# A token decoder layer: two additions of squares placed behind the output weights' low part, one token sum placed at the end of its FFN slot

### Which function is being tuned?

```python
h = W[x] + 2.0 * (lora_A.T[x] @ lora_B.T)                      # 2048 x 512
n = layernorm(h)
q, k, v = split(silu(n @ w_qkv.T))                            # 16 heads x 128
o = scan over blocks of tokens: (q*decay) @ kv + (q @ k.T * decay) @ v
o = norm_w * o * rsqrt(mean(o*o) + 1e-6)                      # mean over all 2048 columns
h = h + (sigmoid(n @ w_gate.T) * o) @ w_out.T
n = layernorm(h)
out = h + (silu(n @ wg.T) * (n @ wu.T)) @ wd.T                # hidden size 2048
```

### What does the change do?

The second addition of squares (`add_squares(p, 1)`) of the last slot of each attention half is left out there. GpSimd does it in the next slot (slot 16, the first of the second half, and the first FFN slot), behind `low_ow` and ahead of `unit_sums`. In the first half's FFN slot 12, VectorE does the third token sum behind the last `o_low` of the slot instead of behind `add_x21`.

```diff
@@ GpSimd, slot
                 if not isinstance(c.s, int) or c.s >= 2:
                     low_ow(pp.s)
                 if isinstance(c.s, int) and c.s == HEADS:
+                    add_squares(pp, 1)
                     unit_sums(n)
@@
-                if not c.first:
+                if not c.first and renew is None:
                     add_squares(p, 1)
@@ GpSimd, f_slot
                 if not third:
                     low_ow(c.s - 2 if c.first or c.second else c.s - 1)
                 if c.first:
+                    add_squares(Slot(2 * PAIRS - 1, 0, 1), 1)
                     unit_sums(c.unit + 1)
@@ VectorE, f_slot
                 add_x21(u, qq[:, 0, :])
-                if static and half == 0 and j == 12:
-                    x_sum_of(3, 3)
                 if carried is carry_chunk:
                     o_low(c.s - 1, 1)
@@
                 if gen is None:
                     o_low(c.s, 0)
                     o_low(c.s, 1)
+                if static and half == 0 and j == 12:
+                    x_sum_of(3, 3)
```

### What did one profiled run look like?

The page is one execution under the profiler, slowest core; times in us unless marked ns, Lnnn a source line. Parts: engine busy times, 40 slices in busy tenths (PEclk is TensorE's granted clock), DMA queues, the critical chain, the costliest instruction groups (busy, mean ns, idle before and its releaser), DMA issues.

```text
span 1604.5 us, 24997 instructions
## 1 busy us (share of the span) xinstructions
PE 1579.8 (98%) x8000; PEld 1325.4 (83%) x8000; DVE 1086.4 (68%) x1716; ACT 740.5 (46%) x1265; POOL 1001.5 (62%) x1005
## 2 busy tenths in 40 slices
PE   6999999999999999999999999999999999999998
PEld 4877888888888888888888888888778877888887
DVE  6616126566666666666677656677998888787777
ACT  5565344544444446445544653563434444333332
POOL 4004047666766677887677766778776679655552
PEclk9999999999999999999999999999999999999999
DMA  6556522222211121221213212214121111411111
GB/s 196 171 168 193 163 87 76 59 62 60 68 60 56 60 72 62 100 75 60 89 52 97 63 59 63 70 53 145 46 99 53 60 40 46 164 52 49 49 59 65
DMA packets 97406, 133.41 MB, mean 83 GB/s; under 512 B 6145, under 2 KB 45057, under 8 KB 97329
## 3 DMA queue, kind: packets, MB, share of 16 engines
q1 hardware_dynamic: 95472, 127.05, 25.2%
q0 software_dynamic: 1280, 4.33, 0.9%
q10 hardware_dynamic: 576, 1.05, 0.2%
HBM read 100.93 MB, written 31.47 MB: 83 GB/s over the span
## 4 chain that ended last, share of the span: by engine, by line
PE 89%; DVE 5%; POOL 3%; issue 1%; ACT 1%; DMA 1%; ACTq 0%; POOLq 0%; DVEq 0%
PE bank_b L1508 7%; PE bank_b L1510 7%; PE bank_b L1509 7%; PE bank_a L1508 5%; PE bank_a L1510 5%; PE bank_a L1509 5%; PE bank_c L1510 4%; PE bank_c L1508 4%; PE bank_c L1509 4%; PE bank_st L1657 3%; PE bank_st L1509 3%; PE bank_st L1510 2%; PE bank_st L1508 2%; PE bank_kv L1508 2%; PE bank_kv L1509 2%; PE bank_kv L1510 2%
## 5 line engine op out<-in xcount | busy, mean ns | idle before, releaser
L493 POOL TENSOR_TENSOR w_lo<-wsum,w_hi 128x512 fp32r<-128x512 f32 x160 | 215.6, 1348 | 113.9 <-ACT w_hi L766 73.3
L493 POOL TENSOR_TENSOR w_lo<-wraw,w_hi 128x512 fp32r<-128x512 f32 (+1 forms) x160 | 166.6, 1052 | 55.3 <-ACT w_hi L771 33.5
L499 POOL TENSOR_TENSOR wsum<-wraw 128x256 f32<-128x256 f32 x80 | 60.2, 753 | 216.3 <-DMA wraw<-attn_w 157.2
L1508 PE MATMUL bank_b<-xs_hi,w_hi 128*128 128x512 f32 x448 | 175.6, 392 | 1.7 <-DVE u L1272 1.6
L1510 PE MATMUL bank_b<-xs_hi,w_lo 128*128 128x512 f32 x448 | 175.0, 391 | 0.0
L1509 PE MATMUL bank_b<-xs_lo,w_hi 128*128 128x512 f32 x448 | 174.7, 390 | 0.0
L882 ACT CAST o_hi<-o 128x512 fp32r<-128x512 f32 x128 | 78.9, 617 | 141.4 <-DVE o L1421 99.9
L1304 DVE TENSOR_TENSOR o_lo<-o,o_hi 128x512 fp32r<-128x512 f32 x128 | 131.1, 1034 | 1.9 <-ACT o_hi L882 1.4
L766 ACT CAST w_hi<-wsum 128x512 fp32r<-128x512 f32 x80 | 49.8, 623 | 177.7 <-POOL wsum L493 90.5
L493 POOL TENSOR_TENSOR ow_lo<-ow_raw,ow_hi 128x512 fp32r<-128x512 f32 x63 | 89.4, 1419 | 48.2 <-ACT ow_hi L788 48.2
L1508 PE MATMUL bank_c<-xs_hi,w_hi 128*128 128x512 f32 x288 | 112.3, 390 | 0.1
(11 more groups left out here) (345 smaller groups left out, 4534.4 us busy)
## 6 DMA issues: line engine op xcount, KB each, us to landing
wraw<-attn_w SPq DMA_DIRECT2D x48, 512.0 KB, 3.8
v_store<-v_out SPq DMA_DIRECT2D x64, 256.0 KB, 2.3
v_toks<-v_store SPq DMA_DIRECT2D x32, 512.0 KB, 3.6
wraw<-ffn_w SPq DMA_DIRECT2D x32, 512.0 KB, 3.7
ow_raw<-wo SPq DMA_DIRECT2D x32, 256.0 KB, 2.6
ow_raw<-wd SPq DMA_DIRECT2D x32, 256.0 KB, 2.6
v_raw<-v_w SPq DMA_DIRECT2D x28, 256.0 KB, 3.8
tab<-t_store SPq DMA_DIRECT2D x32, 128.5 KB, 3.1
```

The costliest lines, as they stand in the source:

```text
L493: return nc.gpsimd.tensor_tensor(to, x, y, ALU.subtract)
L499: nc.gpsimd.tensor_tensor(wsum[:, 2, :], wraw[:, 1, 0:256], wraw[:, 1, 256:512], ALU.add).then_inc(w_sum, 1)
L1508: nc.tensor.matmul(to, w[0], x[0], start=start, stop=False, skip_group_check=True)
```

### What were the times without the change?

| what | value |
|---|---|
| time, median of 3 runs | 1607.54 us (1605.81 to 1607.61) |
| profiled execution, its own time | 1606.29 us |
| its span | 1604.5 us |
| TensorE busy | 1579.8 us (98%), 8000 matmuls |
| VectorE / ScalarE / GpSimd busy | 1086.4 / 740.5 / 1001.5 us |
| chain that ended last, by engine | TensorE 89%, VectorE 5%, GpSimd 3% |
| TensorE's waits for the output weights' low part | 1.8 us in 3 |
| TensorE's waits for VectorE's additions into `acc` | 1.7 us in 2 |
| TensorE's waits for VectorE's `u` | 1.6 us in 4 |
| from start to start of two successive 512-column matmuls | 0.23 us |
| granted TensorE clock | 1.0 |

### What was expected?

TensorE, busy 98% of the span, was taken to bound the kernel, so only stalls could be won. Squares 1.5 plus token sum 0.7 gave 2.2 us off 1607.5, so 1605.3 us, range 1603.2 to 1607.4.

### What happened to the run time?

The kernel needs nearly the same time, 0.17% more.

| | before | after |
|---|---|---|
| time, median of 20 runs | 1606.90 us | 1609.92 us |
| lowest and highest | 1605.49 and 1608.27 us | 1606.35 and 1611.49 us |
| ratio | | 1.0017 (95%: 1.0010 to 1.0023) |
| profiled execution, own time / span | 1606.29 / 1604.5 us | 1607.61 / 1605.8 us |
| TensorE's waits for `ow_lo` | 1.8 us in 3 | 0.2 us in 1 |

The change made the kernel 3.0 us slower, 0.17%; 1605.3 us, 2.2 us faster, had been forecast, and the measured time lies outside the stated range of 1603.2 to 1607.4 us.

What follows compares the result with a forecast made beforehand.

Steps and rivals of the forecast that it cites:

- The squares: Last slot of each attention half: GpSimd's squares behind the output weights' low part end two TensorE waits; gain 1.4 us, up to 1.7.
- The sum, slot 12: FFN slot 12: moving VectorE's 1.70 us token sum to the slot's end frees TensorE's 1.22 us stall before the output additions.
- The step that failed: End of slot 12: VectorE's total work is unchanged, so u2 stays at 1307.4; TensorE loses 0.3 to 0.8 us again.
- The slack: Product needing u2: began near 1308.3, u2 ended at 1307.4, leaving 0.9 us before TensorE's earlier arrival costs time.
- The way to slower: Slot 12's end: VectorE slows beside GpSimd, two chunks' products each wait over 1 us; 1608.5 us; over 0.2% slower: 0.06.
- the likeliest one: Whole kernel: both gains hold, 2.2 us off 1607.5, giving 1605.3 us, 0.14% faster; within 0.2%: 0.72.

### Why was the prediction wrong?

**The main cause.** The move of the token sum to the end of FFN slot 12 makes the whole slowdown: alone it gave 1609.77 us against 1606.72, as the full change gave 1609.92 against 1606.90. The two operations of VectorE that now run ahead of `u2` beside GpSimd's, the pair of `o_lo` and the sum, wait for GpSimd. The move takes a stall of 1.2 us away in slot 12 and makes one of 2.6 us in slot 13, where TensorE waits for VectorE's addition into `u2`; behind this stall TensorE's clock is granted at half. In the profiled execution TensorE goes from 3.65 us ahead to 0.69 us behind within slot 13. Of these 4.3 us, 2.75 are the stall (start to start, from 1304.42, four products after the unit's start at 1298.97, to 1307.17) and 1.6 are the half clock (nine starts in 3.65 us, where 0.23 us each makes 2.07). Another 0.6 us goes in the next two slots, at waits of 0.30 and 0.21 us for `u2`.

**The squares.** The prediction gave 1.4 to 1.7 us for GpSimd adding the squares behind the output weights' low part. Both waits of TensorE went, and in the profile of the changed kernel TensorE was 2.15 us ahead at the first FFN slot; with the squares' moves alone it kept 1.72 us to the end of its profile. The mechanism was right. A gain in the time is not shown: the squares' moves alone gave 1606.07 us against 1606.72 (ratio 0.9993, 0.9984 to 1.0002), and the full change and the sum's move alone are both 3.0 us slower. Two things can eat it. In two of the six profiles with the squares moved TensorE waited about 0.75 us for the low part in the second FFN slot, and lost 0.65 us of its lead there. And of the 53 executions with the squares moved in which the later stall of 2.6 us was absent, shortened or filled, 27 had a mean clock below 1.0, of 52 executions of before 16; that the squares' moves bring this is not shown.

**The sum, slot 12.** The stall in front of the first output product that reuses a bank was to go, for 1.2 to 1.4 us. It did: TensorE gained 1.5 us there, and 1.42 with the sum's move alone.

**The step that failed.** The prediction said of VectorE at the end of slot 12 that "it does the same work in total, so u2 stays there", at 1307.4 us, and so put TensorE's loss at 0.3 to 0.8 us. VectorE had the same work, but not the same time. From the start of `add_x21` to the end of `u2` it took 13.0 us before (1294.40 to 1307.40) and 14.8 us after (1292.21 to 1307.02), and 14.8 us too with the sum's move alone, where `u2` ended at 1309.25, 1.85 us later than before. In the full change `u2` ended 0.38 us earlier, but TensorE came 3.65 us earlier, 2.15 us of it from the squares' moves. The slack was mis-sized a little as well: the product that needs `u2` began at 1308.16, so it was 0.76 us and not 0.9; with `u2` in its place the loss would still have been about 0.7 us. Most of the extra time is VectorE waiting its turn with GpSimd; 0.5 us of it is not, since the eight output additions now follow TensorE's results 0.70 us apart, where they had stood 0.60 us apart on results that were ready. Before, the sum and the additions behind it kept VectorE away from `o_lo` until GpSimd had made its two `xl_lo`. The same lateness of VectorE held back ScalarE, which waited 5.28 us for VectorE's product `o` and cast the output weights at 1306.45 us instead of 1301.83, so that GpSimd stood idle for 2.28 us exactly where VectorE ran its two `o_lo` (1.46 us). After, these ran beside `xl_lo` and `ow_lo` and took 3.49 us, and the sum 2.29 us instead of 1.70. This was shown by taking GpSimd's two operations away: the pair fell back to 1.46 us, the sum to 1.22 us, the stretch from `add_x21` to `u2` to 11.6 us, the stall vanished, and the kernel took 1604.88 us against 1606.04 before. With the sum shrunk to one column instead, 1.23 us went by for two elements, and 1.48 us of stall remained; with both taken away the same operation took 0.16 us. The profile of before held the warning: around 1192 us the same pair of `o_lo` took 3.48 us beside GpSimd, so its 1.46 us in slot 12 was not a duration that moves along with it.

The Trainium skill's page "SBUF — State Buffer", section "SBUF: two separate sides", says that a VectorE operation with two SBUF inputs and a GpSimd operation that reads SBUF hold a shared pair of ports exclusively, each for its whole instruction. The traces agree: 1.23 us against 0.16 us for one and the same small operation, and additions with one input in PSUM kept their 0.69 us beside a busy GpSimd.

**The way to slower.** The prediction named it: the sum or what stands around it slowed beside GpSimd, and two chunks waiting over a microsecond, for 1608.5 us. It gave this no chance of its own; its 0.06 stood for a time over 0.2% slower, and the measured 0.17% lies in the band of 0.2% either way to which it gave 0.72, by another way than the likeliest one. The collision was the right one, but one chunk waited 2.6 us and the next two 0.2 to 0.3 us, and it was priced without the clock. Filling the stall with 12 matmuls whose result nobody uses, with VectorE as late, gave 1607.71 us against 1606.72 before (ratio 1.0004, 0.9995 to 1.0013), a loss of 1.0 us in place of 3.0. By the profiles the clock is 1.7 us of the 4.3 lost in slot 13.

**What is between profile and median.** The profiled execution of the change was only 1.3 us longer in span than that of before; the medians differ by 3.0 us. Each execution has a mean granted clock. Of the 20 runs after, 16 had 0.997 or 0.998 (medians 1610.45 and 1609.98 us), three 0.999 (1608.11) and one 1.0 (1606.35); the profiled one was among the three. Of 52 other runs of before, 36 had 1.0, 14 had 0.999 and two 0.998. A thousandth of the span is 1.6 us, so by this estimate the usual run loses 1.6 to 3.2 us more to the clock than the profiled one. Where in those runs the clock was low is not seen. With the stall filled, all 11 runs were at 0.999 or 1.0, which speaks for the same stall; but one profiled execution of a variant also had half clock in slot 17, behind the narrow matmuls that sum the squares, and lost 1.4 us there. How the rest divides between the two places stays open.

The Trainium skill's page "TensorE: Matmul & The Clock Gate", section "Wait — 56ns, not 53.3ns?", states 426.7 ns from start to start for matmuls of 512 columns at 1.2 GHz and 215.7 ns at 2.4 GHz. The trace agrees at the lower level (0.43 us); at the upper it shows 0.23 us, and the estimates here go by that.

### What carries over to other kernels?

Before moving work within an engine's queue, look at what the other engine of a contending pair does at the new place: VectorE's operations with two inputs in SBUF last as long as GpSimd lets them, and an idle gap of GpSimd that a late VectorE had opened, through ScalarE, closes when VectorE comes earlier. Look up the operation at its other places in the same trace: if it is longer there beside the other engine, the duration at the old place is not safe to move along with it. A stall of TensorE is to be priced with the half clock that can follow it; the one of 1.2 us that was taken away had cost 1.4 us, the one of 2.6 us that came cost 4.3 us. The gain of a stall taken away counts only if the producers behind it have slack for the whole lead, with durations that hold at the new time and not the old one.

### What did the runs show of the hardware?

- An idle time of TensorE of 2.59 us was followed, about 0.8 us after work had begun again, by 3.3 us of granted clock at half; with one of 2.58 us the half clock came at the first matmul behind it; one of 1.48 us in the same place left the clock at 1.0. In another execution 3.3 us of half clock followed sixteen matmuls of two columns (1.84 us) and a wait of only 0.20 us; with the sum's move alone the same matmuls and the same wait of 0.20 us did not bring it.
- A VectorE subtraction of 128x2 elements took 0.16 us with GpSimd idle and 1.23 us behind a GpSimd operation that had begun 0.5 us earlier. A pair of 128x512 with both inputs in SBUF took 1.46 or 3.49 us in the same way, while additions of 128x512 with one input in PSUM stayed at 0.67 to 0.69 us.
- Mean granted clock and time go together from run to run: over the 20 runs of the change, 1606.35 us at 1.0 and a median of 1610.45 us at 0.997.
